# Row sums of the attention layer norms on VectorE instead of TensorE

**Profile.** One profiled execution on the slowest core, in us unless ns is written; L12 is line 12 of the kernel. 1 busy time (PEld: TensorE's weight loads), 2 busy tenths in 40 slices (PEclk: granted clock), 3 DMA queues, 4 the chain that ended last, 5 costly groups with the idle time before them and its releaser, 6 DMA issues.

```text
span 2783.7 us, 32275 instructions; the slowest of 8 cores (2756.9 to 2783.7 us)
## 1 busy us (share of the span) xinstructions
PE 2755.9 (99%) x13792; PEld 1274.2 (46%) x13792; DVE 413.8 (15%) x644; ACT 424.7 (15%) x638; POOL 129.3 (5%) x245
## 2 busy tenths in 40 slices
PE   7999999999999999999999999999999999999998
PEld 2444444444444444444444444444444444444447
DVE  2466653200000000000001362100000000000006
ACT  3233422110000000000100221100000000011002
POOL 1000000000000000000000000000000000000000
PEclk8889999999999999999999999999999999999999
DMA  9434444544444444444444365644444444444451
GB/s 149 77 72 86 95 76 76 95 80 76 76 76 78 77 78 77 77 77 77 76 78 66 61 121 92 104 77 77 76 76 76 76 76 76 76 76 76 76 91 62
DMA packets 46076, 225.29 MB, mean 81 GB/s; under 512 B 4976, under 2 KB 7920, under 8 KB 25968
## 3 DMA queue, kind: packets, MB, share of 16 engines
q0 software_dynamic: 35344, 206.06, 46.3%
q1 hardware_dynamic: 10592, 17.17, 2.0%
HBM read 420.34 MB, written 8.39 MB: 154 GB/s over the span
## 4 chain that ended last, share of the span: by engine, by line
PE 98%; DMA 1%; DVE 0%; POOL 0%; issue 0%; ACT 0%; DVEq 0%; ACTq 0%; POOLq 0%
PE PS L465 71%; PE PS L450 16%; PE PS L413 3%; PE PS L430 2%; PE PS L421 2%; PE PS L560 1%; DMA R<-wv 1%; PE PS L441 0%; PE PS L524 0%; PE PS L518 0%; PE PS L490 0%; PE PS L504 0%; PE PS L536 0%; PE PS L556 0%; PE PS L436 0%
## 5 line engine op out<-in xcount | busy, mean ns | idle before, releaser
L465 PE MATMUL PS<-R,PB 128*128 128x512 bf16 (+1 forms) x9088 | 1935.3, 376 | 0.9 <-ACT R L868 0.9
L465 PEld LDWEIGHTS PS<-R,PB 128*128 128x128 bf16 x9088 | 889.2, 98 | 1046.3 <-issue 1.4
L450 PE MATMUL PS<-X1T,PB 128*128 128x512 bf16 x2048 | 445.1, 379 | 0.2 <-DVE R L649 0.2
L868 ACT ACTIVATE R<-PS,CFS 128x512 bf16<-128x512 f32 x256 | 175.9, 687 | 1577.1 <-PE PS L465 1577.0
L655 DVE SCALAR_TENSOR_TENSOR R<-PS,CFS,X1T 128x512 f32<-128x512 f32 (+1 forms) x40 | 25.8, 644 | 1937.2 <-PE PS L465 1937.2
L450 PEld LDWEIGHTS PS<-X1T,PB 128*128 128x128 bf16 x2048 | 199.5, 98 | 240.2 <-issue 0.7
L860 ACT ACTIVATE TMPA<-PS,CFS 128x512 f32<-128x512 f32 x128 | 87.7, 687 | 310.8 <-PE PS L450 301.9
L649 DVE SCALAR_TENSOR_TENSOR R<-PS,CFS,TMPA 128x512 bf16<-128x512 f32 x128 | 95.8, 750 | 257.4 <-PE PS L450 239.0
L413 PE MATMUL PS<-X1T,PB 128*128 128x512 bf16 x384 | 96.7, 408 | 0.0
L361 POOL DMA_DIRECT2D PB<-h2p x64 | 34.0, 531 | 850.2 <-PE PS L465 850.2
L361 POOL DMA_DIRECT2D PB<-h1p x64 | 34.0, 531 | 794.8 <-PE PS L465 743.8
(11 more groups left out here) (101 smaller groups left out, 605.7 us busy)
## 6 DMA issues: line engine op xcount, KB each, us to landing
PB<-h1p POOLq DMA_DIRECT2D x64, 1024.0 KB, 10.2
PB<-h2p POOLq DMA_DIRECT2D x64, 1024.0 KB, 10.2
PB<-w POOLq DMA_DIRECT2D x64, 512.0 KB, 6.3
PB<-w3p POOLq DMA_DIRECT2D x12, 1024.0 KB, 10.6
R<-xw SPq DMA_DIRECT2D x32, 256.0 KB, 5.7
yT<-R SPq DMA_DIRECT2D x28, 256.0 KB, 3.5
R<-outw POOLq DMA_DIRECT2D x6, 1024.0 KB, 11.2
PB<-wqk POOLq DMA_DIRECT2D x8, 512.0 KB, 35.8
```

What stands on the lines that cost most here:

```text
L450: mm = t.matmul(bank, pb[:, o:o + 128], xs(2 * tb + th, c), start=(c == 0), stop=(c == 7))
L465: mm = t.matmul(bank, pb[:, c * 128:c * 128 + 128], src, start=(c == 0), stop=(c == 31), skip_group_check=True)
L868: s.activation(h1b(ot, th) if kind == "h1" else ub(ot, th), bank, AF.Gelu, scale=cf("s1h" if kind == "h1" else "s2h", ot, 1)).then_inc(don ...
```

**Timings so far.**

| what | value |
|---|---|
| time, median of 3 runs | 2759.77 us (2759.49 to 2759.93) |
| time of the profiled execution | 2785.31 us |
| span of its slowest core (core 0) | 2783.7 us |
| spans of the eight cores | 2756.9 to 2783.7 us |
| PE busy | 2755.9 us (99%) |
| DVE (VectorE) busy | 413.8 us (15%) |
| ACT (ScalarE) busy | 424.7 us (15%) |
| PEclk in the 40 slices | 0.8 in the first three, then 0.9 or more |

**Computes.**

```python
def _layernorm(x, axis=-1, eps=1e-5):
    m = jnp.mean(x, axis=axis, keepdims=True)
    v = jnp.var(x, axis=axis, keepdims=True)
    return (x - m) / jnp.sqrt(v + eps)
...
# attention: a recurrent state per head, decayed by a gate
def step(state, qkv_t):
    q_t, k_t, v_t = qkv_t
    state = gb * state + jnp.einsum('bhi,bhj->bhij', v_t, k_t)
    y_t = jnp.einsum('bhij,bhj->bhi', state, q_t)
    return (state, y_t)
...
# feed-forward: ternary weights w with a scale s per output row
h = silu(_tlin(x, w1_w, w1_s)) * _tlin(x, w2_w, w2_s)
h = gelu(_tlin(h, h1_w, h1_s))
h = gelu(_tlin(h, h2_w, h2_s))
return _tlin(h, w3_w, w3_s)
...
x = _layernorm(x + attention(x))
x = _layernorm(x + feed_forward(x))
```

**Modification.** Normalisations 0 to 2 are handled like 3 to 6: ScalarE squares the rows into an f32 scratch, VectorE adds up the 8 rows and the 8 squared rows (14 additions) during the second chunk of the window (cl == 1), splits the two sums into bf16 parts at the start of the third chunk, and lm and lq take 2 matmuls each instead of 8. ScalarE's bf16 copies of the rows (stat_src) are gone for these. In the order of the tiles lm and lq come three (window 3: two) tiles later. mean_rstd and the applies of the normalisation move later in the third and fourth chunk. The scratch of normalisations 0 to 3 lies in buffers that are free at that time; lm waits for its own two parts only, lq for all four.

```diff
-SUMMED = (3, 4, 5, 6)
+SUMMED = range(7)
...
-            tiles += q[:1] + op + q[1:] + v[:1] + stat + v[1:] + k_tiles(w + 1)
+            tiles += q[:1] + op + q[1:] + v[:4] + stat + v[4:] + k_tiles(w + 1)
         else:
-            tiles += op + u0[:8] + stat + u0[8:24]
+            tiles += op + u0[:10] + stat + u0[10:24]
...
+            if n < 4:
+                return R1f[:, n % 2 * 2048 + i:n % 2 * 2048 + i + m] if i < 2048 else xsf(n, i - 2048, m)
+            return R1f[:, i:i + m]
...
                     if n in SUMMED:
-                        t.wait_ge(v_part, 4 * (n - 3) + 4)
+                        t.wait_ge(v_part, 4 * n + (2 if kind == "lm" else 4))
                         for c in range(2):
                             mm = t.matmul(bank, ONESM, parts(n, 2 * c + (kind == "lq")), start=(c == 0), stop=(c == 1))
...
+            def split_sums(n, j):
+
+                v.wait_ge(v_acc, 14 * n + 13 + j)
+                v.tensor_copy(parts(n, j), sums(n, j)).then_inc(v_part, 1)
+                v.wait_ge(v_part, 4 * n + 2 * j + 1)
+                v.tensor_sub(parts(n, 2 + j), sums(n, j), parts(n, j)).then_inc(v_part, 1)
...
                     kscale(c)
-                    for d in range(d, d + n0):
+                    if ln and cl == 2:
+                        split_sums(w - 1, 0)
+                    for d in range(d, d + 1):
                         dense_out(d)
                     if ln and cl == 2:
-                        mean_rstd(w - 1)
+                        split_sums(w - 1, 1)
+                    for d in range(d + 1, d + n0):
+                        dense_out(d)
                     mask(c, 1)
                     state_decay(c)
+                    if ln and cl == 1:
+                        sum_rows(w - 1, 0)
+                    if ln and cl == 3:
+                        apply(w - 1, 2, 4)
+                    for d in range(d + 1, d + 1 + n1):
+                        dense_out(d)
+                    state_add(c)
+                    if ln and cl == 1:
+                        sum_rows(w - 1, 1)
                     if ln and cl == 3:
                         apply(w - 1, 4, 6)
-                    for d in range(d + 1, d + 1 + n1):
-                        dense_out(d)
-                    if ln and cl == 2:
-                        apply(w - 1, 0, 2)
-                    state_add(c)
                     for d in range(d + 1, d + 1 + n2):
                         dense_out(d)
+                    if ln and cl == 1:
+                        sum_rows(w - 1, 2)
                     if ln and cl == 2:
-                        apply(w - 1, 2, 4)
+                        mean_rstd(w - 1)
+                        apply(w - 1, 0, 2)
                     if ln and cl == 3:
                         apply(w - 1, 6, 8)
                     for d in range(d + 1, d + 1 + n3):
                         dense_out(d)
+                    if ln and cl == 1:
+                        sum_rows(w - 1, 3)
...
             def squares(n, k):
...
-                if n == 3 and k == 0:
-                    s.wait_ge(v_st, NCH)
+                if n < 4 and k == 0:
+                    s.wait_ge(p_dn, AT[("op", n, 7)] + 1)
...
                     y_store(c, 0)
                     for d in range(d + 1, d + 1 + n1):
                         dense_out(d)
                     if ln and cl == 1:
-                        stat_src(w - 1, 2)
+                        squares(w - 1, 1)
+                    if ln and cl == 2:
+                        rstd(w - 1)
                     for d in range(d + 1, d + 1 + n2):
                         dense_out(d)
                     state_cast(c)
                     y_store(c, 1)
                     if ln and cl == 1:
-                        stat_src(w - 1, 3)
+                        squares(w - 1, 2)
                     for d in range(d + 1, d + 1 + n3):
                         dense_out(d)
                     if ln and cl == 0:
-                        stat_src(w - 1, 0)
+                        squares(w - 1, 0)
+                    if ln and cl == 1:
+                        squares(w - 1, 3)
```

More of the change, by code:

```diff
@@ L281, in ln_src, with xsf @@
             return AT[("op", n, oc)] if n < 4 else AT[("w3", 0, oc, n - 4)] if n < 6 else AT[("w3", 1, oc, n - 6)]
+        def xsf(slot, i, m):
+            return X1T[:].bitcast(F32)[:, slot * 2048 + i:slot * 2048 + i + m]
         def scratch(n, i, m):
             if n == 6:
-                return TMPA[:, i:i + m] if i < 1024 else X1T[:].bitcast(F32)[:, i - 1024:i - 1024 + m]
-            o = 12288 if n == 3 else 0
-            return R1f[:, o + i:o + i + m]
+                return TMPA[:, i:i + m] if i < 1024 else xsf(0, i - 1024, m)
+            if n < 4:
+                return R1f[:, n % 2 * 2048 + i:n % 2 * 2048 + i + m] if i < 2048 else xsf(n, i - 2048, m)
+            return R1f[:, i:i + m]
         def sums(n, i):
@@ L438, in dense @@
                         return
-                    t.wait_ge(s_rb, 8 * min(n, 3) + 8)
+                    t.wait_ge(s_rb, 8)
                     for c in range(8):
@@ L676, in sum_rows @@
             def sum_rows(n, k):
-                i, first = n - 3, 14 * (n - 3) + (4 * k - 2 if k else 0)
+                first = 14 * n + (4 * k - 2 if k else 0)
                 for r in (0, 1):
@@ L682, in sum_rows @@
                     v.tensor_add(sums(n, 0), ln_row(n, 0), ln_row(n, 1)).then_inc(v_acc, 1)
-                    v.wait_ge(s_sq, 4 * i + 1)
+                    v.wait_ge(s_sq, 4 * n + 1)
                     v.tensor_add(sums(n, 1), scratch(n, 0, 512), scratch(n, 512, 512)).then_inc(v_acc, 1)
@@ L688, in sum_rows @@
                     v.tensor_add(sums(n, 0), sums(n, 0), ln_row(n, 2 * k + r)).then_inc(v_acc, 1)
-                    v.wait_ge(s_sq, 4 * i + k + 1)
+                    v.wait_ge(s_sq, 4 * n + k + 1)
                     v.wait_ge(v_acc, first + 2 * r)
                     v.tensor_add(sums(n, 1), sums(n, 1), scratch(n, 512 * r, 512)).then_inc(v_acc, 1)
[L693 to L701, removed]
+            def split_sums(n, j):
[3 more added lines that the diff above has]
+                v.tensor_sub(parts(n, 2 + j), sums(n, j), parts(n, j)).then_inc(v_part, 1)
             def qscale(c):
@@ L808, in _ @@
                     else:
-                        split_sums(summing[0])
+                        split_sums(summing[0], 0)
+                        split_sums(summing[0], 1)
                     summing[1] += 1
@@ L875, in stat_src @@
                 s.copy(ln_b(n, 2 * k, 2), ln_row(n, 2 * k, 2)).then_inc(s_rb, 1)
-                if n < 4:
-                    s.wait_ge(p_dn, AT[("op", n, 7)] + 1)
                 s.activation(ln_q(n, 2 * k, 2), ln_row(n, 2 * k, 2), AF.Square).then_inc(s_rb, 1)
             def squares(n, k):
-                i = n - 3
                 for r in (0, 1):
                     s.wait_ge(*evac(ln_src(n, 2 * k + r)))
-                if n == 3 and k == 0:
-                    s.wait_ge(v_st, NCH)
-                if k or i:
-                    s.wait_ge(v_acc, 14 * i + (4 * k - 2 if k else 0))
+                if n < 4 and k == 0:
+                    s.wait_ge(p_dn, AT[("op", n, 7)] + 1)
+                if k or n:
+                    s.wait_ge(v_acc, 14 * n + (4 * k - 2 if k else 0))
                 s.activation(scratch(n, 0, 1024).rearrange("p (c t) -> p c t", c=2), ln_row(n, 2 * k, 2), AF.Square
@@ L947, in _ @@
                         dense_out(d)
[L948 to L951, removed]
                     y_store(c, 0)
```

**After the run.** The edit hardly moved the run time (+0.39%).

| what | before | after |
|---|---|---|
| time, median of 6 runs | 2759.85 us | 2770.68 us |
| ratio, with its 95% interval | | 1.0039 (1.0025 to 1.0053) |
| time of the profiled execution | 2785.31 us | 2770.37 us |
| spans of the eight cores | 2756.9 to 2783.7 us | 2766.2 to 2768.8 us |

The change makes the kernel slower by 10.8 us.

What follows compares the result with a forecast made beforehand. TensorE was taken to bound the whole kernel, busy 99% of the span. Per window 3.5 us of waits against 2.6 us saved lost 0.9 us, 2.7 us in three, taken as about 2 us: 2762 us, range 2754 to 2768 us.

Steps and rivals of the forecast that it cites:

- the cost of a wait: TensorE in the third chunk, windows 1 to 3: new waits counted as standing time, an estimated 3.5 us per window.
- 3.5 us of new waits: Per window, third chunk: TensorE waits 1.7 us for the mean, 1.3 us more after it, about 0.5 us for a bank.
- 2.6 us saved per window: TensorE's statistics: 16 full matmuls take 3.45 us, four of 16 stay, so 2.6 us go, 7.8 us in three windows.
- the predicted waits of 1.7 us for the mean and 1.3 us for the mean square: Third chunk: TensorE ready about 259.1 waits until 260.8 for the first split; done at 261.3, it waits until 262.6.
- The 0.5 us expected for a bank behind them: Third chunk: after its two statistics waits TensorE waits about 0.5 us for the bank of the mean.
- The discount from 2.7 to "about 2 us": Loss over three windows taken as about 2 us, since waits may be smaller where VectorE uses its small gaps.
- The other side: VectorE and ScalarE interleave better, waits shrink to under 1 us per window, time ends at 2753 us; faster 0.2.

**Why the prediction was wrong.**

**Main cause of the measured outcome.** The change took 36 matmuls (7.8 us) from TensorE and made it wait for VectorE in the third chunk of windows 1 to 3 of the attention stage, 9.5 us in all, and behind these waits the chip granted TensorE a lower clock. On core 5 the three windows became 9.1 us longer (of the 10.5 us by which its whole span grew; the other 1.4 us were not traced). With the waits filled by useless matmuls, and everything else as in the change, they became only 3.5 us longer, and the kernel was about 4 us slower than before instead of 10.8. So 5.6 of the 9.1 us are the low clock, and 3.5 us are waits beyond the saving. That is more than 9.5 less 7.8 us: at the full clock TensorE comes to its waits earlier and stands longer, so the idle time seen in the change is too small a measure of VectorE's delay.

**The step that failed: the cost of a wait.** The prediction summed 3.5 us of new waits against 2.6 us saved per window, 2.7 us lost in three, and took 2762 us; the kernel took 2770.7 us. It counted a wait as the time in which TensorE stands still and had no term for what the engine does afterwards. That term is the larger part of the loss, 5.6 of 9.1 us. In window 1 on core 5 the state's matmuls took 0.64 us instead of 0.44, 16 value matmuls 5.19 us instead of 3.63, and the mean granted clock was 0.83 in that stretch of 20 us. The pair of matmuls right behind the wait for the mean ran at the lower of the clock's two levels, 1.2 instead of 2.4 GHz: it took 1.01 us, and takes 0.59 us at the higher one. With the 5.6 us the prediction's own 2762 us would have been about 2768. The Trainium skill (TensorE: Matmul & The Clock Gate, "A second HAM failure mode: psum-queue depth-cycling") describes a like case: short idles between groups of matmuls make the clock fall and recover over and over, and the throughput then suffers from that. The trace agrees that short idles are enough: in window 1 on core 5, 0.60 and 1.55 us with short attention matmuls between them stood before the first slow pair, and in windows 1 and 2 no single one of these waits was longer than 1.64 us on any core, yet the clock fell on all eight. It differs in that the clock fell once per window, not over and over.

**What was right.** VectorE was the cause, and it was late by about what was said: the predicted waits of 1.7 us for the mean and 1.3 us for the mean square measured 1.55 and 0.72 us in window 1 on core 5. On the six cores where the mean's pair still ran at the full clock there the second one was 1.14 us, so its 0.72 us is short because of the slow pair before it. The 0.5 us expected for a bank behind them did not show; instead the attention output waited 0.60 us for a mask. That is 2.87 us of idle time on core 5 in each of windows 1 and 2 (the second: 2.86), a little less than the 3.5 us estimated.

**What was mis-sized besides.** One number stood for all three windows, but in window 3 the mean comes before the attention output, after two tiles instead of three, and waited 3.83 us. The discount from 2.7 to "about 2 us", because VectorE might use its small gaps, went the wrong way: before the third pair of squares VectorE idled for 2.44 us, since ScalarE makes them only behind the attention output. All costs but the clock come to 3.5 us in the three windows, where the sum had 2.7.

**The other side.** Under 1 us of waits per window and 2753 us was given as the way to a faster kernel. The mechanism exists: with the statistics four or five tiles later, the last additions behind the third chunk's key scaling, the normalisation's last steps in the fourth chunk and the residual rows waited for in halves, the same work of VectorE left 1.2 us of new waits in three windows and gave 2754.5 and 2756.7 us, where the kernel before took about 2761. The change's own placement does not reach it. Without the halves, but with all else the same, the gain was eaten up by a wait for the residual rows, and the time was that of the kernel before (ratio 0.9999).

**What to carry to other kernels.**

Moving work off the engine that sets the time pays only if that engine never waits for the result; lay out the other engine's operations in order of time, wait by wait, as far as the next consumer of everything that moves with them. Price each new wait of TensorE twice, as idle time and as the slower matmuls that may follow it (here 5.6 us in three windows; a wait of 2.4 us put into the kernel before had them in 14 of 24 cases). To tell the two apart in a trace that shows both, fill the wait with matmuls into a free bank: what comes back was the clock.

**What the runs showed of the hardware.**

The fall of the clock need not coincide with the wait. In window 3 of the change, on core 5, the mean's two matmuls right behind the wait of 3.83 us still ran at full speed, and those of the mean square, a little later, at half:

```profile
311.70 0.59 PE L440 MATMUL PS<-X1T,CBS 128*128 128x512 bf16 x2 [3.83 <-DVE X1T L702]
...
313.24 1.04 PE L440 MATMUL PS<-X1T,CBS 128*128 128x512 bf16 x2
```

On the seven other cores the first of the two pairs took 1.01 us already; in window 1 three cores ran both pairs in 0.59 us, and the clock fell behind them.

A wait of 2.4 to 2.5 us for VectorE, put into the kernel before and changing nothing else, lowered the clock in 14 of 24 cases (three cores in window 1, three in window 2, all eight in window 3). A wait of 1.0 us for the last key projection, which the kernel before has on six cores, did so on none of them. What decides stays open: the change's shorter waits, several behind each other, lowered it in all 16 cases of windows 1 and 2. Useless matmuls in these waits, written to a bank that is overwritten later, kept the clock at 1.00 in all 24 cases: the kernel loses 4 us with the engine busy for nothing, and 10.8 us with it standing still.
